# A second stage with SiLU from ScalarE's own table and 1/Z as a logarithm in the exponential's bias: two function tables per round and a new order of a round

### Which function is being tuned?

```python
h = tok(x)                                  # patches, layernorm, linear, layernorm, + pos
h = h + attn(_layernorm(h))                 # 16 heads
# feed-forward on f = _layernorm(h), 64*37 tokens, D = 256
q = (f @ Wq).reshape(b, t, 2, H, 64)        # H = 4 product-key heads
sim = einsum('btphn,hkpn->pbthk', q, keys)  # 2 x 4 x 64 similarities a token
scores, pk = top 8 of the 8 x 8 sums of the top 8 of each half
w = einsum('btd,bthkd->bthk', f, down_embed[idx])   # 1024 experts
w = silu(w) * softmax(scores)
experts = einsum('bthk,bthkd->btd', w, up_embed[idx])
mlp = silu(f @ Wg + bg) * (f @ Wu + bu) @ Wd + bd   # 1024 features
out = h + mlp + experts
```

### Which lines change?

SiLU is taken from ScalarE's own table, for the gates (with the bias, straight out of PSUM) and for the experts, so tanh and the VectorE steps after it are gone. The order of a round changes on ScalarE (normalisation of the tile t+4 ahead of the softmax, expert SiLU in the round after its product) and on VectorE (the split of hfT at the end of an odd round rather than within the next one, the pair sums behind the top pairs).

```diff
+            def mlp(c):
+                dve.wait_ge(q["gate_ready"], c + 1)
+                dve.wait_ge(q["up_ready"], c + 1)
...
+                dve.tensor_tensor(hid[...], gate[:, :, 0:w], upp[:, c % 2, :, 0:w], ALU.mult)
-            def expert_silu(c):       # DVE
-                dve.scalar_tensor_tensor(silu2[...], de_t[...], 1.0, features(ps_e, p), ALU.add, ALU.mult)
-            def mlp_a(c):
-                dve.scalar_tensor_tensor(gate_t[...], gate_t[...], 1.0, gate[...], ALU.add, ALU.mult)
-                dve.reciprocal(rz[:, :], zsum[:, :]).then_inc(q["rz_ready"], 1)
+            def log_sum_exp(t):
+                dve.wait_ge(q["negm_ready"], t + 1)
+                dve.wait_ge(q["log_ready"], t + 1)
+                dve.tensor_tensor(neg_lse[:, :], neg_m[:, :], log_z[:, :], ALU.subtract)
...
   # VectorE, round t (now = the tile exists)
                     if now:
                         top_keys(dve, t)
                         top_pairs(dve, t)
-                    if t % 2 == 0 and t // 2 + 1 < NP:
-                        split_hfT(dve, t // 2 + 1)
-                    if t == -1:
-                        expert_silu(0)
+                        best_pairs(dve, t)
+                        relative(dve, t)
+                    if c - 1 < 2 * NP:
+                        mlp(c - 1)
                     if now:
                         pair_sums(t, 0)
-                        best_pairs(dve, t)
-                        relative(dve, t)
                         pair_sums(t, 1)
-                    if c - 1 < 2 * NP:
-                        mlp_a(c - 1)
-                    if now:
+                        head_sums(t)
                         pair_sums(t, 2)
-                        normaliser(t)
+                        log_sum_exp(t)
+                        pair_sums(t, 3)
                     if t >= 1:
                         weights(t - 1)
                     if now:
-                        pair_sums(t, 3)
-                    if c - 1 < 2 * NP:
-                        mlp_b(c - 1)
-                    if now:
                         pick(t, 0)
-                    if c < 2 * NP:
-                        expert_silu(c)
-                    if now:
                         pick(t, 1)
...
                     if now:
                         pick(t, 2)
+                        pick(t, 3)
+                        rest_of(t)
...
                     if t >= 1:
                         result(t - 1)
-                    if now:
-                        pick(t, 3)
-                        rest_of(t)
+                    if t % 2 and (t + 3) // 2 < NP:
+                        split_hfT(dve, (t + 3) // 2)
...
   # ScalarE
                     for i in range(HM):
...
                                               ACT.Identity, bias=bg[:, m:m + 1])     # before
+                                              ACT.Silu, bias=bg[:, m:m + 1])
-                    act.activation(gate_t[:, :, 0:w], gate[:, :, 0:w], ACT.Tanh, scale=0.5)
+                def expert_silu(c):
+                    act.activation(silu2[...], features(ps_e, p), ACT.Silu).then_inc(q["silu_ready"], 1)
+                def log_sums(t):
+                    act.wait_ge(q["z_ready"], t + 1)
+                    act.activation(log_z[:, :], zsum[:, :], ACT.Ln).then_inc(q["log_ready"], 1)
                 def shares(t, n):
-                    act.wait_ge(q["negm_ready"], t + 1)
+                    act.wait_ge(q["lse_ready"], t + 1)
                     act.wait_ge(q["pair_ready"], PH * t + n + 1)
-                    act.activation(epair[:, n, :, :], pair[:, n, :, :], ACT.Exp, bias=neg_m[:, n:n + 1])
-                    act.wait_ge(q["rz_ready"], t + 1)
-                    act.activation(epair[:, n, :, :], epair[:, n, :, :], ACT.Copy, scale=rz[:, n:n + 1])
+                    act.activation(epair[:, n, :, :], pair[:, n, :, :], ACT.Exp, bias=neg_lse[:, n:n + 1])
...
                     if c - 1 < 2 * NP:
                         gates(c - 1)
+                        if now:
+                            expert_silu(c - 1)
...
+                    if 4 <= t + 4 < NB:
+                        norm_f(act, t + 4)
                     if now:
+                        act.preload_act_table_set("natural_log_exp_and_others")
                         exp_best(t)
-                        shares(t, 0)
-                        shares(t, 1)
-                    if c < 2 * NP:
-                        expert_tanh(act, c)
-                    if now:
-                        shares(t, 2)
+                        log_sums(t)
+                        for n in range(PH):
+                            shares(t, n)
+                        if c - 1 < 2 * NP - 1:
+                            act.preload_act_table_set("silu_and_others")
                     if c < 2 * NP:
                         ups(c)
                     if 1 <= t + 1 < NB:
                         copy_sims(act, t + 1)
-                    if now:
-                        shares(t, 3)
-                    if 4 <= t + 4 < NB:
-                        norm_f(act, t + 4)
```

More of the change, by code:

```diff
@@ L149, in vit_tower @@
         sims = sb("sims", [128, 2, 2, PH, NK])
-        de_t = sb("de_t", [128, HM, PW])
         top = sb("top", [128, 2, PH, T8])
@@ L155, in vit_tower @@
         neg_m = sb("neg_m", [128, PH])
+        neg_lse = sb("neg_lse", [128, PH])
         with ExitStack() as cp:
@@ L190, in vit_tower @@
         b_names = ("stf_ready mvf_ready vef_ready rstdf_ready negmean_ready shift_ready hf_ready hxb_ready "
-                   "hfT_ps hi_ready lo_ready sim_ps sims_ready e_ps e_tanh gate_ps up_ps gate_ready gate_t_ready "
+                   "hfT_ps hi_ready lo_ready sim_ps sims_ready e_ps gate_ps up_ps gate_ready "
                    "up_ready silu_ready top_ready grid_ready best_ready rel_ready negm_ready erel_ready z_ready "
-                   "rz_ready pair_ready exp_ready epair_ready picked_ready act_ready hid_ready sum_ready rest_ready "
+                   "log_ready lse_ready pair_ready epair_ready picked_ready hid_ready sum_ready rest_ready "
                    "low_done high_done last_ready coefT_ps wT_ready out_ps res_ready const_ready").split()
@@ L285, in copy_sims @@
                            ACT.Copy).then_inc(q["sims_ready"], 1)
[L287 to L292, removed]
         def stats(dve, t):
@@ L347, in best_pairs @@
             dve.wait_ge(q["grid_ready"], t + 1)
-            if t:
-                dve.wait_ge(q["exp_ready"], PH * t)
             for n in range(PH):
@@ L925, in _ @@
                 copy_sims(act, 0)
-                expert_tanh(act, 0)
             @block.tensor
@@ L1124, in vit_tower @@
             gate = sbb("gate", [128, HM, PW])
-            gate_t = sbb("gate_t", [128, HM, PW])
             upp = sbb("upp", [128, 2, HM, PW])
@@ L1130, in vit_tower @@
             zsum = sbb("zsum", [128, PH])
-            rz = sbb("rz", [128, PH])
+            log_z = sbb("log_z", [128, PH])
             pair = sbb("pair", [128, PH, XR, NK])
@@ L1210, in _ @@
                 dve.wait_ge(q["const_ready"], 1)
-                def expert_silu(c):
+                def mlp(c):
                     p, half = c // 2, c % 2
                     w = width(p)
[L1216 to L1220, removed]
-                def mlp_a(c):
[L1223 to L1231, removed]
+                    dve.wait_ge(q["gate_ready"], c + 1)
                     dve.wait_ge(q["up_ready"], c + 1)
@@ L1234, in mlp_b, with head_sums @@
                         dve.wait_ge(q["out_ps"], 2 * p - 2)
-                    dve.scalar_tensor_tensor(hid[:, p % 2, half * HM:(half + 1) * HM, 0:w], gate_t[:, :, 0:w], 0.5,
-                                             upp[:, c % 2, :, 0:w], ALU.mult, ALU.mult).then_inc(q["hid_ready"], 1)
-                def normaliser(t):
+                    dve.tensor_tensor(hid[:, p % 2, half * HM:(half + 1) * HM, 0:w], gate[:, :, 0:w],
+                                      upp[:, c % 2, :, 0:w], ALU.mult).then_inc(q["hid_ready"], 1)
+                def head_sums(t):
                     dve.wait_ge(q["erel_ready"], t + 1)
-                    if t:
-                        dve.wait_ge(q["epair_ready"], PH * t)
                     dve.tensor_reduce(zsum[:, :], erel[:, :, :], AX, ALU.add).then_inc(q["z_ready"], 1)
-                    dve.wait_ge(q["z_ready"], t + 1)
-                    dve.reciprocal(rz[:, :], zsum[:, :]).then_inc(q["rz_ready"], 1)
+                def log_sum_exp(t):
+                    dve.wait_ge(q["negm_ready"], t + 1)
+                    dve.wait_ge(q["log_ready"], t + 1)
+                    dve.tensor_tensor(neg_lse[:, :], neg_m[:, :], log_z[:, :], ALU.subtract).then_inc(q["lse_ready"], 1)
                 def pair_sums(t, n):
@@ L1295, in weights @@
                         dve.wait_ge(q["out_ps"], t)
-                    dve.scalar_tensor_tensor(wT[:, :, :], silu2[:, p % 2, :, cols], 0.5,
```

(32 more changed lines are left out.)

### What does the profiler show before the change?

How to read it: one execution, slowest core, us unless ns; L and a number is a source line. 1 busy time by engine, 2 the same in 40 slices (tenths; PEclk the granted TensorE clock), 3 DMA queues, 4 the chain that set the end, 5 groups by cost and what they waited for, 6 DMA issues and landing times.

```text
span 714.8 us, 16393 instructions
## 1 busy us (share of the span) xinstructions
PE 652.1 (91%) x6168; PEld 582.6 (82%) x6168; DVE 578.1 (81%) x1176; ACT 418.5 (59%) x715; POOL 254.8 (36%) x431
## 2 busy tenths in 40 slices
PE   5799999999999988896898998989899898999967
PEld 4678888888888876796797998979799797989855
DVE  5468888888888986488788796988879798799885
ACT  2244553544535454477686866677766676876662
POOL 1156666566675657003222132321213232010110
PEclk9689999999999999998999999999999999999979
DMA  9581212222122010103332133332323333133330
GB/s 253 168 303 48 91 48 90 61 74 89 46 90 62 34 43 7 40 16 66 82 75 63 27 81 82 82 82 49 71 45 82 81 67 71 25 67 70 74 66 12
DMA packets 25683, 53.29 MB, mean 75 GB/s; under 512 B 3782, under 2 KB 14320, under 8 KB 24928
## 3 DMA queue, kind: packets, MB, share of 16 engines
q1 hardware_dynamic: 19744, 33.56, 15.0%
q0 software_dynamic: 5184, 18.88, 14.0%
q10 hardware_dynamic: 704, 0.19, 0.2%
HBM read 28.87 MB, written 4.85 MB: 47 GB/s over the span
## 4 chain that ended last, share of the span: by engine, by line
DVE 20%; PE 17%; ACT 11%; issue 10%; ACTq 0%; DVEq 0%; POOL 0%; POOLq 0%
DVE pair L1252 6%; ACT epair L1391 5%; PE ps_o L1433 4%; DVE pair L1265 3%; ACT upp L1377 2%; PE ps_s L1446 2%; DVE gate_t L1225 2%; PE ps_s L214 2%; PE ps_s L216 2%; PE ps_s L215 2%; DVE top L335 2%; ACT de_t L291 1%; PE ps_o L1455 1%; DVE silu L1219 1%; PE ps_yl L214 1%
## 5 line engine op out<-in xcount | busy, mean ns | idle before, releaser
L1190 POOL DMA_DIRECT2D coef<-pair x36 | 31.8, 884 | 289.0 <-DVE pair L1265 221.7
L1395 ACT ACTIVATE epair<-epair,rz 128x1024 f32<-128x1024 f32 x76 | 87.6, 1153 | 45.1 <-DVE rz L1244 43.3
L612 POOL TENSOR_TENSOR diag<-nident,mx 112x448 bf16<-112x448 f32 x88 | 85.1, 989 | 32.7 <-DVE mx L706 32.7
L1252 DVE TENSOR_TENSOR pair<-sims 128x1024 f32<-128x1024 f32 x76 | 96.3, 1267 | 0.0
L1391 ACT ACTIVATE epair<-pair,neg_m 128x1024 f32<-128x1024 f32 x76 | 87.0, 1145 | 0.0
L1455 PE MATMUL ps_o<-up,wT 128*128 128x256 f32 x304 | 71.4, 389 | 3.7 <-DVE wT L1296 3.7
L871 ACT ACTIVATE kT<-ps_x,bk 128x112 f32<-128x112 f32 x44 | 13.2, 351 | 102.8 <-PE ps_x L1015 102.8
L1455 PEld LDWEIGHTS ps_o<-up,wT 128*128 128x128 f32 x304 | 59.3, 196 | 13.4 <-DVE wT L1296 4.3
L1433 PE MATMUL ps_o<-wd,hid 128*128 128x256 f32 x304 | 68.9, 380 | 0.7 <-DVE res L1305 0.7
L1265 DVE SCALAR_TENSOR_TENSOR pair<-pair,best,epair 128x1024 f32<-128x1024 f32 x38 | 48.7, 1281 | 19.6 <-ACT epair L1395 19.6
L1433 PEld LDWEIGHTS ps_o<-wd,hid 128*128 128x128 f32 x304 | 56.6, 191 | 7.9 <-issue 1.0
(11 more groups left out here) (145 smaller groups left out, 1877.2 us busy)
## 6 DMA issues: line engine op xcount, KB each, us to landing
coef<-pair POOLq DMA_DIRECT2D x36, 512.0 KB, 4.6
xT<-in_xT SPq DMA_DIRECT2D x22, 336.0 KB, 4.4
xin<-in_x SPq DMA_DIRECT2D x22, 336.0 KB, 4.6
hx<-h_dram SPq DMA_DIRECT2D x19, 128.0 KB, 3.5
hr<-h_dram SPq DMA_DIRECT2D x19, 128.0 KB, 2.0
h_dram<-h SPq DMA_DIRECT2D x21, 111.0 KB
out<-res SPq DMA_DIRECT2D x18, 128.0 KB, 3.5
down<-in_down SPq DMA_DIRECT2D x1, 1024.0 KB, 7.0
```

Source lines behind the costliest of these rows:

```text
L612: pool.tensor_tensor(diag[0:C, heads, :], nident[:, :].unsqueeze(1).to_broadcast([C, HB, C]), mx[:, heads].unsqueeze(2).to_broadcast([C, H ...
L1252: dve.tensor_tensor(pair[:, n, :, :], sims[:, t % 2, 0, n, 0:XR].unsqueeze(2).to_broadcast([128, XR, NK]), sims[:, t % 2, 1, n, :].unsquee ...
L1395: act.activation(epair[:, n, :, :], epair[:, n, :, :], ACT.Copy, scale=rz[:, n:n + 1]).then_inc(q["epair_ready"], 1)
```

### What were the times without the change?

| | |
|---|---|
| time, median of 3 runs | 716.98 us |
| profiled execution: own time, span | 716.58 us, 714.8 us |
| TensorE (PE) busy | 652.1 us, 91% |
| VectorE (DVE) busy | 578.1 us, 81% |
| ScalarE (ACT) busy | 418.5 us, 59% |
| GpSimd (POOL) busy | 254.8 us, 36% |
| chain that ended last | DVE 20%, PE 17%, ACT 11%, issue 10% |
| top keys of the first and of the last tile | 306.3 us, 686.1 us |
| transposes of the next pair's input, engine idle before them for hf | up to 3.4 us each time |

### Did it help?

The kernel now needs 6.6% less time.

The kernel after takes 669.09 us (median of 4 runs, 668.14 to 670.77) against 717.0 us before: ratio 0.9338, 95% interval 0.9314 to 0.9363, so 6.6% faster.

What follows compares the result with a forecast made beforehand. TensorE was taken to bound the second stage, busy 276.25 of 300 us. Gains of 27 (hf wait), 7 (clock), 3 (DMA) and 3 (last tile) less 8 (new waits) made 32 us: 685 us, range 674 to 699 us.

Steps and rivals of the forecast that it cites:

- the main gain: Second stage, TensorE's 3.4 us wait for hf per pair of rounds: normalisation ahead of the softmax removes it, 8 x 3.4 = 27 us.
- the clock's term: Second stage, matmuls at about half speed for some 3 us after each hf wait: up to 15 us, counted as 7.
- TensorE is the limit: Second stage: TensorE busy 276.25 of 300 us at mean clock 0.95, so only its idle time and slow clock can be won.
- Waits for the coefficients' DMA: Second stage: waits for the coefficients' DMA give another 2 to 3 us, counted as 3.
- the late copy of the similarities and other new waits: ScalarE's copy half a microsecond late for the transposes, 8 x 0.5 = 4 us back; small new waits another 4.
- The last tile: Last tile, where nothing overlaps: four passes go and a table load comes, 3 us gained.
- The rival: Table loads cost twice 1.28 us, expert SiLU late: 1.5 us more waits in 19 rounds, about 722 us; slower given 0.04.

### Why the prediction named the right side and was 16 us too careful

**The main cause.** The kernel got faster because the second pass over the softmax shares, four passes of 1.15 us a round on ScalarE, is gone. Taken out of the kernel before by itself (with ScalarE's wait for 1/Z, and the shares left undivided), with the order and all of VectorE's work unchanged, it brings 716.09 to 669.63 us, where the whole change brings 717.0 to 669.09. These passes lay in a loop of VectorE and ScalarE (top keys, head sums, 1/Z, shares, last head, next top keys) that was longer than TensorE's own round of 18.3 us; with the normalisation of hf moved out of its way the loop alone measured 20.3 us. With them cut, TensorE's own work sets the round: it is busy for 200 of 200 us at full clock.

Two steps failed: the reason given for the main gain (the place of one instruction), and the size of the clock's term, 7 us where 19.4 us were measured. The second made most of the 16 us.

**"TensorE is the limit, so the change can win only its idle time and its slow clock."** Right, and it is the frame that holds: of the 48.4 us between the two spans 29.0 us are idle time and 19.4 us are the same 6168 matmuls in less busy time.

**"The wait of 3.4 us for hf goes because its normalisation moves ahead of the softmax: 27 us."** The amount was about right, the reason was wrong. The wait over the whole of each kernel (total us, times, longest), before and after:

```profile
PE ps_x L246 <- ACT hf L328: 24.9, 8, 3.4
...
PE ps_x L246 <- ACT hf L321: 1.5, 1, 1.5
```

The 1.5 us lie ahead of the rounds in both; 7 waits in the rounds, 23.4 us, are gone. But with the normalisation moved by itself the kernel took 703.02 us for 714.86, 12 us where 27 us and the clock behind them were forecast, and the transposes waited 17.0 us for the copied similarities instead. With it put back to the end in the kernel after, the time was 669.62 us, no difference that can be told. I read the last releaser of the wait as its cause. Followed back, the kernel before's wait was the end of a chain that closed on itself over two rounds. Pieces of it, in order (start us, us, what):

```profile
431.96 0.66 PE ps_x L246 x4
...
443.26 1.76 PE ps_s L1446 x16
...
463.17 0.19 DVE rz L1244
...
474.02 0.59 ACT hf L328
474.66 1.11 PE ps_x L246 x4
```

Of these 42.7 us, 13 us are TensorE's, from the transposes to the end of the coefficients' transposes at 445.02 us, part of it at the slow clock; 18 us are VectorE's up to 1/Z; and 11 us are ScalarE's, with all four second passes and, last, the normalisation. Moving the normalisation out of it uncovers the loop of 20.3 us a round; to get below that, something in that loop has to go.

**"The clock gives back 7 us of up to 15."** This is the term that was mis-sized: 19.4 us. Behind each wait TensorE worked at half of its full clock, 1.2 instead of 2.4 GHz, for about 3 us, as this window of the kernel before shows, right behind one of the waits of 3.4 us:

```profile
560.00:563.00 3.00, 3.00 (x14) 3.00 (x15) 2.90 (x14) 0.60 (x1) 1.42 (x4) 0.50 0.48 119
```

Each such stretch cost some 1.5 us, in almost every pair of rounds; the slices at 325 to 350 us (granted clock 0.82) and 675 to 700 us (0.80), which also hold waits for the coefficients' DMA, had more. The mean clock of 0.95 over 300 us already said 15 us for that stretch alone, and I halved it with no row to do so. The mean granted clock of the whole span, 0.955 before and 0.980 after, gives 714.8 x 0.045 - 666.4 x 0.020 = 19 us, an estimate that agrees with the busy time. The Trainium skill, "TensorE: Matmul & The Clock Gate", section "What's actually happening", gives 1.2 GHz as TensorE's clock after idling and 2.4 GHz when it is kept busy; the trace agrees, with 0.50 in this window and 1.00 from 400 to 600 us in the kernel after.

**"Waits for the coefficients' DMA give another 2 to 3 us."** Too small: over the whole second stage they were 7.3 us in 3 times, and all of it is gone, with 2.0 us of wait for the gates. The forecast read them from 380 us on only, where they were 3.7 us.

**"8 us come back through the late copy of the similarities and other new waits."** 3.6 us did, none of it in the steady rounds or through that copy. TensorE waits for nothing from 380 to 600 us in the kernel after. ScalarE's copy of the similarities ends at 449.59 us in a round whose transposes begin at 450.94, so the place that I estimated as half a microsecond late is 1.35 us early. What came in is at the start of the stage: TensorE's wait for the experts' SiLU there, once 1.8 us, is now

```profile
PE ps_yl L214 <- ACT silu L1340: 5.4, 2, 2.7
```

**"The last tile gains 3 us."** It gained nothing: 28.6 us for 28.7 from the last tile's top keys to the end. ScalarE's passes were not on the path there. What TensorE does last is the experts' output of the tile before, the last down projection, the last transposes and the last experts' output, one behind the other, and the first of them waits for VectorE's product of SiLU and shares of the tile before (`wT`). From the start of that product to the end it is 714.8 - 693.2 = 21.6 us in the kernel before and 666.4 - 645.6 = 20.8 us in the kernel after, where it starts 0.7 us later behind the top keys.

**The rival, that table loads cost double and the late expert SiLU hurts every round, at 722 us.** It did not happen with the work cut. A load cost about its own 1.28 us, as shown below. The late SiLU would have hurt without the cut: the new order with all the old work, which has no table loads, took 754.86 us, with TensorE waiting 30.4 us in 18 times for the experts' SiLU. The 722 us were also added up wrongly: 1.5 us in each of 19 rounds are 28.5 us, on top of 717 about 745. The cut is what makes this order harmless. The order itself earns nothing by time: the old order with the same passes cut, tanh in SiLU's place, the division left out and no table loads took 667.7 us. What it is good for is that it needs two table loads a round; more of them, with SiLU and exponentials interleaved as in the old order, was not tried.

### What carries over to other kernels?

When one engine waits for another in every round, follow the chain past the last releaser until it closes on itself, and sum it: a change helps by what it takes out of that loop, and only until the next longer limit is reached, another loop or the busiest engine's own time. Here moving one instruction won 12 us and renamed the wait; taking out four passes, and the wait before them, won 46 us, all that the whole change did within the noise. For an engine with waits long enough to lose its clock, count the drop of its busy time beside its idle time; here it was two fifths of the gain.

### What did the runs show of the hardware?

A switch of ScalarE's function table costs little more than the load itself. One stretch of a round of the kernel after (start us, us):

```profile
441.95 4.27 ACT L1366 ACTIVATE epair<-pair,neg_lse 128x1024 f32<-128x1024 f32 x4 [1.00 <-DVE neg_lse L1219]
446.24 1.28 ACT L1391 ACT_TABLE_LOAD   x1
447.54 1.56 ACT L1350 ACTIVATE upp<-ps_s,bu 128x256 f32<-128x256 f32 x4
```

The load starts 0.02 us after the shares end and the next instruction 0.02 us after the load, so with the overlap of about 0.1 us that neighbouring activations have (a little later the gates end at 455.89 us and the experts' SiLU starts at 455.76) the switch costs some 1.4 us, an estimate. The Trainium skill, "ScalarE: Activation LUTs", section "What ACT_TABLE_LOAD costs", puts 1283 ns on the load, which the 1283 ns of the trace confirm, and a drain of about 1380 ns on top, 2.66 us in all; here the drain is not seen in any of the 37 loads, whose two groups have 0.3 us of idle time before them each. Nor is it seen behind them: the 19 small exponentials that follow one group have 0.2 us of idle time before them in all.

VectorE was busy for 193.57 of 200 us beside a TensorE that never waited, in the kernel before with the second pass over the shares left out. A high busy share of a second engine did not limit this kernel; the length of the loop through it did.
